# Mixture of experts: result rows scattered by an index carried in the row, and a combine of plain loads

### What does this kernel compute?

```python
# t = t + _L3_ffn_ref(_ln_t(t), gate_w, w1, b1, w2, b2)
probs = jax.nn.softmax(xf @ gate_w.T, axis=-1)
topk_vals, topk_idx = jax.lax.top_k(probs, K)                  # K = 2
topk_vals = topk_vals / topk_vals.sum(-1, keepdims=True)
flat_e = topk_idx.reshape(N * K)
pos = jnp.cumsum(onehot, axis=0)[jnp.arange(N * K), flat_e] - 1
keep = pos < C
buf = jnp.zeros((E, C + 1, Dx), x.dtype).at[flat_e, pos_safe].set(xf[token_ids])
h = jax.nn.gelu(jnp.einsum('ecd,edf->ecf', buf[:, :C], w1) + b1[:, None, :])
expert_out = jnp.einsum('ecf,efd->ecd', h, w2) + b2[:, None, :]
gathered = expert_out[flat_e, jnp.minimum(pos_safe, C - 1)]
w = (topk_vals.reshape(N * K) * keep)
out = (gathered * w[:, None]).reshape(N, K, Dx).sum(axis=1)
```

### What does the change do?

Rows of `dram_buf` are 132 numbers wide instead of 128; number 128 holds where the result is to go, written by GpSimd into the tile of rows before each half of the sends (first choice of all tokens, then second choice). The experts read this number, turn it into an index, and scatter their result rows with GpSimd's indirect DMAs to `dram_y`, which is in the order of the tokens; the store by SyncE and `dram_eo` fall away. Slots that no token has filled carry an index beyond the tensor and are skipped. `dram_y` is set to zero for each image during its scan stage. The combine loses its loop and its gathers: for each image gates, residual and result rows are loaded by plain DMAs into one of four buffers, and ScalarE issues the stores.

```diff
 SKIP = 1 << 20
+CW = C + 4
 Q_TERMS, K_TERMS = (1, 1, 2, 1, 3, 2), (1, 2, 1, 3, 1, 2)
...
                   ("first", 24), ("iota16", 16), ("iota8", 8), ("rank8", 8),
-                  ("eps", 1), ("krow", 1)):
+                  ("eps", 1), ("krow", 1), ("ids", NT)):
     CF[_name] = (_at, _at + _n)
...
     put(f, CF, "eps", 1e-5)
+    put(f, CF, "ids", 2.0 * (p * NT + np.arange(NT)) - 2.0 * T - SKIP)
     put(f, CF, "krow", (p % PAIR_ROWS >= 3 * K3) & (p % PAIR_ROWS < 3 * K3 + 3))
...
     k.carry = s("carry", [P, NE])
-    k.A5, k.to = s("A5", [P, NT, C]), s("to", [P, NT, 2], U32)
+    k.A5, k.to = s("A5", [P, NT, CW]), s("to", [P, NT, 2], U32)
+    k.ids = s("ids", [P, NT])
...
                     sp.dma_start(rows, k.A5[:, 0:r, :]).then_inc(k.cleared, 16)
-                k.clears = n // r
+                for part in A["zero"].rearrange("p (q r c) -> q p r c", r=r, c=C):
+                    sp.dma_start(part, k.A5[:, 0:r, 0:C]).then_inc(k.cleared, 16)
+                k.clears = n // r + NT // r
                 sp.wait_ge(z.loaded, 16 * (len(loads) + len(late)))
...
             nc.vector.tensor_copy(k.cb[:], cb[:, 0:NCB16])
+            nc.vector.tensor_copy(k.ids[:], k.cst("ids"))
             nc.vector.tensor_copy(k.sel3[:].rearrange("p w t r c -> p (w t r c)"), cb[:, NCB16:NCB])
...
             nc, "x_in tr_ps tr_sb link gn_ps ve lnv rstd g main_ps main_sb xp_ps xp_sb dt_ps dt_abs "
-                "a_link dt_ln relu dt_rdy dtn_ps split clear sent conv c_link db_rdy") as (block, z):
+                "a_link dt_ln relu dt_rdy dtn_ps split clear sent marked conv c_link db_rdy") as (block, z):
         t = tiles(nc, ctx, "l0_project_")
...
             pool.wait_ge(z.clear, 3)
-            send_rows(nc, pool, A, k, z.sent)
+            send_rows(nc, pool, A, k, z.sent, z.marked)

...
-def l0_scan(nc, k, m):
+def l0_scan(nc, A, k, b, m):

...
     with ExitStack() as ctx, stage(
-            nc, "b_ps c_ps ysum y_out a_rdy c_rdy u_rdy h_rdy hc_rdy end_rdy") as (block, z):
+            nc, "b_ps c_ps ysum y_out a_rdy c_rdy u_rdy h_rdy hc_rdy end_rdy blank") as (block, z):
         t = tiles(nc, ctx, "l0_scan_")
...
         sel = k.cstb("sel").rearrange("p (n c) -> p n c", n=DS)[0:SPLIT_ROWS]
+
+        @block.sync
+        def _(sp):
+            rows = A["y"][bass.ds(b, 1)].rearrange("a p n -> p (a n)")
+            for a in range(2):
+                sp.dma_start(rows[:, a * NT * C:(a + 1) * NT * C], A["zero"]).then_inc(z.blank, 16)
+            sp.wait_ge(z.blank, 32)

...
-def send_rows(nc, pool, A, k, sent):
+def send_rows(nc, pool, A, k, sent, marked):

     pool.wait_ge(k.cleared, 16 * k.clears)
-    for j in range(NT):
-        for a in range(2):
+    nc.gpsimd.tensor_copy(k.A5[:, :, C], k.ids[:]).then_inc(marked, 1)
+    for a in range(2):
+        pool.wait_ge(marked, a + 1)
+        for j in range(NT):
             nc.gpsimd.indirect_dma_start(
...
                 in_=k.A5[:, j, :], in_offset=None, bounds_check=NE * A["cap"] - 1, oob_is_err=False).then_inc(sent, 16)
-    pool.wait_ge(sent, 16 * 2 * NT)
+        pool.wait_ge(sent, 16 * (a + 1) * NT)
+        if a == 0:
+            nc.gpsimd.tensor_scalar(k.A5[:, :, C], k.ids[:], 1.0, None, ALU.add).then_inc(marked, 1)
+    nc.gpsimd.tensor_scalar(k.ids[:], k.ids[:], 2.0 * T, None, ALU.add)
     nc.gpsimd.dma_reset(range(sent.num, sent.num + 1))
...

-    with stage(nc, "sent") as (block, z):
+    with stage(nc, "sent marked") as (block, z):
         @block.gpsimd
         def _(pool):
-            send_rows(nc, pool, A, k, z.sent)
+            send_rows(nc, pool, A, k, z.sent, z.marked)

...
         ex, ps, ok = t("ex", [P, NT, 2]), t("ps", [P, NT, 2]), t("ok", [P, NT, 2])
-        slot, gate = t("slot", [P, NT, 2], U32), t("gate", [P, NT, 2])
+        gate = t("gate", [P, NT, 2])

...
             sp.wait_ge(z.routed, 1)
-            sp.dma_start(at("slot"), slot[:]).then_inc(z.saved, 16)
             sp.dma_start(at("gate"), gate[:]).then_inc(z.saved, 16)
-            sp.wait_ge(z.saved, 48)
+            sp.wait_ge(z.saved, 32)

...
         def _(pe):
-            transpose_tiles(nc, pe, k, k.A5, z.tr_ps, z.tr_sb, z.a_rdy)
+            transpose_tiles(nc, pe, k, k.A5[:, :, 0:C], z.tr_ps, z.tr_sb, z.a_rdy)
             for i, (j0, n) in enumerate(GROUPS):
...
             norm_refine(nc, link, mv[:, :, 1], tmp[:], rstd[:])
-            norm_apply(nc, k.X, mv, rstd, k.A5, z.a_rdy)
+            norm_apply(nc, k.X, mv, rstd, k.A5[:, :, 0:C], z.a_rdy)

...
             link(v.scalar_tensor_tensor(ps[:], ex[:], float(cap), ps[:], ALU.mult, ALU.add))
-            v.tensor_copy(slot[:], ps[:])
             link(v.tensor_tensor(gate[:], gate[:], ok[:], ALU.mult))
...
     NB = 2 * NX
-    with ExitStack() as ctx, stage(nc, "w_in0 w_in1 x_in0 x_in1 x_in2 tr_ps tr_sb h_ps h_sb o_ps o_sb stored0 stored1") as (block, z):
+    with ExitStack() as ctx, stage(nc, "w_in0 w_in1 x_in0 x_in1 x_in2 tr_ps tr_sb at_rdy h_ps h_sb o_ps o_sb put0 put1 put2") as (block, z):
         t = tiles(nc, ctx, "l3_expert_")
...
         w_in = (z.w_in0, z.w_in1)
-        x_in, stored = (z.x_in0, z.x_in1, z.x_in2), (z.stored0, z.stored1)
-        x, xT = t("xe", [R, 3, S, C]), t("xeT", [P, 2, W])
-        h, o = t("h", [P, 2, NF, W]), t("o", [R, 2, S, C])
+        x_in, put = (z.x_in0, z.x_in1, z.x_in2), (z.put0, z.put1, z.put2)
+        x, xT, to = t("xe", [R, 3, S, CW]), t("xeT", [P, 2, W]), t("at", [R, 3, S], U32)
+        h, o = t("h", [P, 2, NF, W]), t("o", [R, 3, S, C])
+        y = A["y"].rearrange("b p (n c) -> (b p n) c", c=C)
         def rows(n, q):
...
             return A["L3_ffn_" + n][bass.ds(2 * e + i, 1)]
-
-        def store(sp, q):
-            sp.wait_ge(z.o_sb, q + 1)
-            sp.dma_start(rows("eo", q), o[:, q % 2]).then_inc(stored[q % 2], 16)

...
                     sp.wait_ge(z.tr_ps, q - 2)
+                    sp.wait_ge(z.at_rdy, q - 2)
                 sp.dma_start(x[:, q % 3], rows("buf", q)).then_inc(x_in[q % 3], 16)
-                if q >= 4:
-                    store(sp, q - 4)
-            for q in range(NB - 4, NB):
-                store(sp, q)
-            for i in range(2):
-                sp.wait_ge(stored[i], 16 * ((NB + 1 - i) // 2))
+
+        @block.gpsimd
+        def _(pool):
+            for q in range(NB):
+                pool.wait_ge(z.o_sb, q + 1)
+                for s in range(S):
+                    nc.gpsimd.indirect_dma_start(
+                        out=y, out_offset=bass.IndirectOffsetOnAxis(ap=to[:, q % 3, s:s + 1], axis=0),
+                        in_=o[:, q % 3, s, :], in_offset=None, bounds_check=y.shape[0] - 1, oob_is_err=False).then_inc(put[q % 3], 16)
+            for i in range(3):
+                pool.wait_ge(put[i], 16 * S * ((NB + 2 - i) // 3))
+                nc.gpsimd.dma_reset(range(put[i].num, put[i].num + 1))

...
                 for s in range(S):
-                    ins = nc.tensor.transpose(bank[:, q % 2, s * R:(s + 1) * R], x[:, q % 3, s, :], k.cst("ident")[0:R, 0:R])
+                    ins = nc.tensor.transpose(bank[:, q % 2, s * R:(s + 1) * R], x[:, q % 3, s, 0:C], k.cst("ident")[0:R, 0:R])
                 ins.then_inc(z.tr_ps, 1)
...
                     nc.vector.tensor_copy(xT[:, q % 2, :], bank[:, q % 2, 0:W]).then_inc(z.tr_sb, 1)
+                    if q >= 3:
+                        dve.wait_ge(put[q % 3], 16 * S * (q // 3))
+                    nc.vector.tensor_scalar(to[:, q % 3, :], x[:, q % 3, :, C], float(SKIP), None, ALU.add).then_inc(z.at_rdy, 1)
                 if q:
...
                     dve.wait_ge(z.o_ps, p + 1)
-                    if p >= 2:
-                        dve.wait_ge(stored[p % 2], 16 * (p // 2))
-                    nc.vector.tensor_tensor(o[:, p % 2], bank[0:R, 6 + p % 2, 0:S * C].rearrange("p (s c) -> p s c", c=C),
+                    if p >= 3:
+                        dve.wait_ge(put[p % 3], 16 * S * (p // 3))
+                    nc.vector.tensor_tensor(o[:, p % 3], bank[0:R, 6 + p % 2, 0:S * C].rearrange("p (s c) -> p s c", c=C),
                                             mid(b2[:, p // NX], S), ALU.add).then_inc(z.o_sb, 1)
...
-def l3_combine(nc, A, k, b, out):
-
-    with ExitStack() as ctx, stage(nc, "slot_in0 slot_in1 x_in0 x_in1 got0 got1 first summed stored") as (block, z):
+def l3_combine(nc, A, k, images, out):
+
+    RING = 4
+    with ExitStack() as ctx, stage(nc, "in0 in1 in2 in3 first summed stored0 stored1 stored2 stored3") as (block, z):
         t = tiles(nc, ctx, "l3_combine_")
-        x, g = t("x", [P, 2, NT, C]), t("g", [P, 2, NT, 2, C])
-        slot, gate = t("slot", [P, 2, NT, 2], U32), t("gate", [P, 2, NT, 2])
-        slot_in, x_in, got = (z.slot_in0, z.slot_in1), (z.x_in0, z.x_in1), (z.got0, z.got1)
-
-        def at(a, i):
-            return a[bass.ds(2 * b + i, 1)]
+        x, y, gate = t("x", [P, RING, NT, C]), t("y", [P, RING, NT, 2, C]), t("gate", [P, RING, NT, 2])
```

(67 more changed lines are left out.)

### Where does the old version spend its time?

The page is one execution under the profiler, slowest core; times in us unless marked ns, Lnnn a source line. Parts: engine busy times, 40 slices in busy tenths (PEclk is TensorE's granted clock), DMA queues, the critical chain, the costliest instruction groups (busy, mean ns, idle before and its releaser), DMA issues. The chain is left out here.

```text
span 10800.3 us, 120794 instructions
## 1 busy us (share of the span) xinstructions
PE 7892.1 (73%) x43454; PEld 3746.8 (35%) x43454; DVE 7047.2 (65%) x12925; ACT 4516.0 (42%) x7182; POOL 2500.0 (23%) x1384
## 2 busy tenths in 40 slices
PE   5777777796777777697777778697777778696720
PEld 2352325323352325323352325323353225323520
DVE  6757586676867686676866586676866686672111
ACT  3443544363433544354434544354434544353200
POOL 3400142003500152003500052102500052101046
PEclk9987899788987899788987899788987899788965
DMA  2010000100010000100010000100010000101222
GB/s 68 1 45 1 19 0 1 45 1 18 0 45 1 17 3 1 45 1 18 0 45 1 13 3 1 45 1 13 0 45 1 11 1 1 45 1 30 65 77 80
DMA packets 167775, 218.39 MB, mean 20 GB/s; under 512 B 42307, under 2 KB 134510, under 8 KB 163728
## 3 DMA queue, kind: packets, MB, share of 16 engines
q1 hardware_dynamic: 147600, 179.87, 6.2%
q0 software_dynamic: 19584, 30.78, 1.0%
HBM read 116.32 MB, written 101.74 MB: 20 GB/s over the span
## 5 line engine op out<-in xcount | busy, mean ns | idle before, releaser
L1666 DVE TENSOR_REDUCE l_attention_mx<-bank 128x1 f32<-128x512 f32 (+3 forms) x2880 | 1765.6, 658 | 648.1 <-PE bank L1520 337.6
L1618 ACT ACTIVATE l_attention_pr<-bank 128x1024 f32<-128x1024 f32 (+3 forms) x1856 | 1414.6, 798 | 1086.8 <-PE bank L1542 589.5
L669 POOL TENSOR_TENSOR l_scan_hc<-l_scan_state,l_scan_cbc 128x960 f32<-128x960 f32 (+1 forms) x640 | 1368.8, 2139 | 1250.9 <-DVE l_scan_state L656 1242.4
L1520 PE MATMUL bank<-l_attention_K,l_attention_Q 48*128 48x512 f16 (+3 forms) x3200 | 1109.7, 414 | 61.2 <-DVE l_attention_mx L1666 46.8
L601 PE MATMUL bank<-l_scan_hc,cf 128*128 128x480 f32 (+1 forms) x2560 | 1139.0, 565 | 13.2 <-POOL l_scan_hc L669 13.2
L656 DVE TENSOR_TENSOR_SCAN l_scan_state<-bank,l_scan_end,l_scan_u 128x480 f32<-128x480 f32 (+1 forms) x1024 | 1133.2, 1147 | 0.0
L1538 PE MATMUL bank<-l_attention_Q,l_attention_K 51*128 51x512 f16 (+3 forms) x3712 | 822.8, 354 | 50.2 <-DMA l_attention_Q<-l_attention_rows 35.8
L1553 PE MATMUL bank<-l_attention_pr,l_attention_V 128*32 128x512 f32 (+3 forms) x7424 | 856.5, 537 | 0.0
L640 DVE TENSOR_TENSOR l_scan_u<-xc,bank 128x960 f32<-128x960 f32 (+1 forms) x640 | 695.9, 1087 | 202.6 <-PE bank L583 202.6
L484 POOL MEMSET gpad<- 128x2500 f32 x8 | 17.5, 2182 | 2979.8 <-POOLq L123 2979.8
L907 PEld LDWEIGHTS bank<-l_attention_V,l_attention_pr 128*128 128x128 f32 x5184 | 688.0, 193 | 53.9 <-ACT l_attention_pr L945 3.2
(11 more groups left out here) (343 smaller groups left out, 12455.2 us busy)
## 6 DMA issues: line engine op xcount, KB each, us to landing
dram_parts<-l_attention_hl SPq DMA_DIRECT2D x64, 576.0 KB, 11.0
l_attention_Q<-dram_parts SPq DMA_DIRECT2D x48, 576.0 KB, 7.7
l_attention_K<-dram_parts SPq DMA_DIRECT2D x48, 576.0 KB, 8.0
dram_buf<-A SPq DMA_DIRECT2D x10, 1152.0 KB, 13.5
l_expert_xe<-dram_buf SPq DMA_DIRECT2D x48, 240.0 KB, 3.3
dram_eo<-l_expert_o SPq DMA_DIRECT2D x48, 240.0 KB, 2.8
X<-in_x SPq DMA_DIRECT2D x16, 576.0 KB, 7.3
dram_t<-X SPq DMA_DIRECT2D x8, 1152.0 KB
```

What stands on the lines that cost most here:

```text
L669: nc.gpsimd.tensor_tensor(hc[:, s % (LAG + 1), :, 0:w], state[:, s % LONG, :, 0:w], mid(cbc[:, s % RING, 0:w], NH2), ALU.mult).then_inc(z. ...
L1520: ins = nc.tensor.matmul(bank[:, b, a * n * P:(a + 1) * n * P], Q[at:at + ROWS, r, j * P:(j + 1) * P], K[at:at + ROWS, r, m0 * P:(m0 + n) ...
L1618: nc.scalar.activation(pr[:, at:at + 2, c0:c0 + w], bank[:, 2 * (e % 2):2 * (e % 2) + 2, c0:c0 + w], ACT.Exp).then_inc(z.p_rdy, 1)
L1666: nc.vector.tensor_reduce(mx[:, units[u][0], h0:h0 + 2 * nh - 1:2, j, m0 // GN], bank[:, first_bank((what, x)), 0:nh * n * P].rearrange("p ...
```

### How fast was the old version?

| | before |
|---|---|
| median of 3 runs | 10803.44 us (10800.29 to 10816.79) |
| profiled execution: its own time, its span | 10801.93 us, 10800.3 us |
| PE, DVE, ACT, POOL busy, share of the span | 73%, 65%, 42%, 23% |
| hardware DMA queue | 147600 packets, 179.87 MB, 6.2% of 16 engines' span |
| software DMA queue (indirect DMAs) | 19584 packets, 30.78 MB, 1.0% |
| send of the last image, expert loop, combine loop | from about 9840, 9895 and 10346 us to the end at 10800 |

### What did the forecast say?

Only the program's end, the combine waiting on POOL's gathers, was taken as bound by what the change touches; 10803 - 285 (combine) + 26 (experts) + 3 (last send) - 3 (save) = 10544 us, range 10500 to 10600 us.

### Did it help?

Change in run time: -2.9%.

| | before | after |
|---|---|---|
| median | 10810.12 us (4 runs, 10800.29 to 10826.71) | 10494.59 us (4 runs, 10482.48 to 10501.51) |
| ratio, 95% interval | | 0.9705 (0.9689 to 0.9722) |
| profiled execution: its own time, its span | 10801.93 us, 10800.3 us | 10499.56 us, 10497.8 us |

The profiled executions split as follows; a stage begins with its first DMA issue by SyncE (by this rule the expert loop of before begins at 9888.8 us, and not at about 9895).

The account below looks back on a forecast made before the run.

Parts of the forecast that it names:

- the gathers bound the end of the kernel: Combine: of 454 us POOL is busy 284.77 us with 288 gathers; issuing them needs 360 us, loop passes add the rest.
- the sum of DVE (77 us) would hide below the loads: New combine: DVE's 77 us of sums hide below the transfers; only the last sum of 9.7 us comes behind.
- the size of the new combine: Combine without gathers: 170 us including last sum and last store, saving about 285 us.
- The rate: New combine: 37.7 MB for eight images at 268 to 290 GB/s for full engines, 130 to 141 us.
- A surcharge for 512-byte rows: New combine: some loss to 512-byte rows makes 150 us out of 130 to 141 us.
- The ends: New combine: last sum of 9.7 us and last store come behind the 150 us, making 170 us.
- The cost in the experts: End of four expert passes: scatters, their landing and semaphore resets cost 6 to 7 us a pass, 26 us in all.
- The send of the last image: After the last image's gates: only this send shows, costing 3 us.
- the sends in the image loop: Image loop: waiting between send halves costs a few us, hidden because POOL idled 58.44 us before its first scan product.
- the clearing of the result tensor: Image loop: clearing y runs under the scan, with no cost added to the sum.
- one save less in the route: Route in the image loop: one save less gives 3 us back.
- The one rival that it priced: Combine stays 450 us at 84 GB/s, scatters add 1 us in each of 48 blocks: 10875 us; slower 0.02.

### Why the time fell, and why by more than predicted

**The main cause.** The combine of before waited for GpSimd, which issued 288 gathers one after the other at 1.25 us each. DVE, which has only 77 us of sums to do there, spent 372.2 us waiting for gathers before and 29.5 us waiting for plain loads after (us in total, times, longest):

```profile
DVE l_combine_x L1975 <- DMA l_combine_g<-dram_eo,l_combine_slot: 372.2, 8, 55.4
```

```profile
DVE l_combine_x L1992 <- DMA l_combine_y<-dram_y: 29.5, 3, 21.2
```

With the gathers replaced by plain loads into a ring of four buffers the combine went from 452.3 to 103.1 us. With the gathers alone gone and the loop of pairs kept it took 149.8 us, and with the ring of four alone and the gathers kept 401.7 us (one run). So about 300 us of the 349 us belong to the gathers, whichever part is taken first, and about 50 us to the ring.

**That the gathers bound the end of the kernel** was read rightly: POOL was busy 284.77 us of the last 454, the DMA engines only 0.29. That the sum of DVE (77 us) would hide below the loads held too: it is busy 76.58 us of 104 after the change.

**The step that failed is the size of the new combine.** The prediction gave it 170 us; it took 103.1 us. That is 67 us, more than the whole miss of 49 us. The prediction had built it from three pieces, and the kernel with all its loads cut to 512-byte rows, whose combine took 129.4 us, separates the first from the other two:

- The rate. 268 to 290 GB/s for full engines was worked out from shares and bytes of stretches in which much of the traffic was short: gathers and stores of 512-byte rows in the combine of before, and 1.2 KB a packet on average in the hardware queue over the whole span (179.87 MB in 147600 packets). For rows of 512 bytes it is right: that run's engines, 0.97 busy, moved 292 GB/s, and its 129.4 us stand at the 130 us that the prediction had as its lower figure. But the changed combine reads its residual in runs of 9 KB and its result rows in runs of 18 KB, and its engines moved 365 GB/s at the same share of 0.97. Long runs in place of 512-byte rows are worth 26.3 us. The Trainium skill, DMA: Bandwidth & Descriptors, section Why small descriptors are slow (HBM only), gives a fixed overhead of about 3 cycles for each packet beside one cycle for 32 bytes; worked out for each row of 512 bytes that is 16 of 19 cycles, 0.84 as an estimate. The traces show the direction and a larger loss, 306 GB/s against 411 GB/s while loads are served, or 0.74.
- A surcharge for 512-byte rows. 130 to 141 us were raised to 150, although the rate was already taken from such rows. That counted the loss twice.
- The ends. 20 us were added for the last sum and the last store. The loads of the ring, the sums and the stores of earlier images overlap up to the last 6 us, in which only a store is left: the DMA engines are still 0.82 busy in the last 18 us. Surcharge and ends together are the other 40.6 us (170 - 129.4); no run parts them.

That loads and stores use two queues is not where the rate comes from: with the stores on the queue of the loads the combine took 107.9 us at 351 GB/s (one run).

**The cost in the experts** was predicted as 26 us, by four scatters of 1.3 us behind each of the last two outputs of a pass and their landing. It was 23.8 us: 10.4 us from the last output to the next stage against 4.5 us before, four times. With plain stores put back the expert loop fell from 483.0 to 459.1 us, the 459.2 us of before. That a block's period holds its four scatters was right as well.

**The send of the last image** was put at 3 us and cost 2.8 us on the way from the last gates to the experts.

**A second step that failed: the sends in the image loop.** The sends in two halves and the clearing of the result tensor were predicted to be hidden there, and one save less in the route was to give 3 us back. The profiled image loop ends 20.1 us later than before. The seven profiled kernels separate this; two have the old image loop (the kernel before, and the one with the ring alone and the gathers kept) and five have the new one.

| us, all eight images | old image loop, two kernels | new image loop, five kernels |
|---|---|---|
| first stage, over the sends: load of the image to DVE's first instruction of the scan | 898.7 and 902.0 | 915.0 to 917.4 |
| DVE in the scan stage, over the clearing: first to last instruction | 2179.3 and 2179.9 | 2178.5 to 2180.5 |
| from the second attention layer's first store to the save of the residual, which the change does not touch | 4562 and 4585 | 4558 to 4575 |

The first stage became about 16 us longer, 2 us an image, in every kernel with the new sends, and the sends are all that was changed in its code. It is not the end of the sends that is waited for: in the second image POOL is done with them at 1358 us, and the scan begins at 1408 us. Which part of them costs it (the wider rows, the numbers that POOL writes, the two halves) was not tried. The clearing under the scan was hidden as predicted. The save that fell away gave back what was predicted, 31.8 us in most images against 32.2 us from the save of the residual to that of the gates. The rest is scatter of stages that the change does not touch.

**The sum.** With the figures of the profiled execution it closes: 67 us too much for the combine and 2 us too much for the experts, less 23 us too little for the image loop (20 us of cost instead of 3 us of gain), are the 46 us between 10544 and 10498. So the miss of the image loop hid a third of the miss of the combine.

**The range** was 10500 to 10600 us and the time 10494.59 us. The range allowed 44 us on the lower side, while one term of the sum, which was raised twice over its own estimate, held 67 us. The one rival that it priced lay on the slow side: a combine of 450 us, and scatters that hold up DVE. Neither came: the combine took 103.1 us, and the blocks of the experts kept their pace of 8.33 us.

### What carries over to other kernels?

A DMA rate worked out as bytes over share holds only for the transfer length of the stretch it comes from: before using it for new loads, compare packets and bytes, and when the new runs are of kilobytes, give the range room on the fast side. Where a stage waits for GpSimd to issue indirect DMAs (1.25 us for each 128 rows here) and nothing else is busy, move the indirection to a stage that has a period to hide it in, here 8.33 us for four of them; what is left is what sticks out at the end of each pass. A ring of buffers and the removal of the gathers were worth nearly the same in either order: the ring 50.6 us with the gathers kept and 46.7 us without them. Work put under a stage that has room for it can still lengthen the stage, as the sends did by 2 us an image: compare the stage over all its passes, and not only the engine's idle time at its end.

### What did the runs show that was not expected?

- The combine after moves 365 GB/s over its whole 103 us and 405 GB/s in its best stretch of 20 us, loads and stores together. The Trainium skill, DMA: Bandwidth & Descriptors, section Where 436 GB/s comes from, puts the limit of HBM for one core at about 358 GB/s, as half of what two cores share, and names a transfer of 16 MB measured at 425 GB/s beside it. This kernel runs on one core, and its 365 and 405 GB/s lie between the two.
- Full engines gave 411 GB/s on loads in runs of 9 and 18 KB, 306 GB/s on loads of 512-byte rows, and about 295 GB/s on stores of 512-byte rows, each by bytes over share.
- The sends lengthened the first stage of each image by about 2 us, though POOL was done with them some 50 us before that stage ended.
- Gathers that run beside DVE's sums take 2.06 to 3.11 us now and then, where one takes 0.94 us alone. In the combine with the ring and the gathers this added about 23 us in 288 gathers, and all 20 gathers of more than 1.0 us lay beside a sum; whether it is the sums that slow them was not tried.
